# Splitting the feed-forward up products 128 and 64, with two 64-row parts on the two halves of the array

### What is the reference?

```python
n2 = _ln(h, g2, b2)                                   # (x - mean) * rsqrt(var + eps) * g2 + b2
ffn = jax.nn.gelu(n2 @ W1 + bf1, approximate=False) @ W2 + bf2
return h + ffn
```

### What was edited?

The features are split 128 and 64 instead of 96 and 96. The 64 upper features exist twice, on partitions 0 to 63 and 64 to 127: in `W1` (loaded twice), in `n2` (normalized twice, so that the transposes give both copies) and in `g2`. For tiles 0 to 3 the full 128-row products of a tile in bank U0 and one in U1 are issued, and then their two 64-row products, the first on the upper rows of the array and the second on the lower, each into its own bank. Tiles 4 and 5 use a 128-row product and a 64-row product on partitions 0 to 63. The bias row is gone: the bias is a column now (`bias1`, computed at the start by twelve one-column products) and is added by gelu, which therefore is called once per tile, six times per image instead of three. The two first up groups are one call now, which waits at its beginning for `c_out` too.

```diff
--- before.py
+++ after.py
@@ -1154,16 +1154,18 @@
 
     KA, KB1 = HF + 2, HF + 1
     W = {n: halves(KA, D) for n in ("Wk", "Wv", "Wq", "Wo", "Wmq")}
-    W1 = halves(KB1, F)
+    W1 = take(2 * F).rearrange("p (f n) -> p f n", f=2)
     W2 = take(FT * D).rearrange("p (t n) -> p t n", t=FT)
     Wm1 = [take(D)[0:KA] for _ in range(2)]
     Wm0 = W["Wmq"][0:HF, 0]
     brow = {n: take(D)[HF:KA] for n in ("bk", "bv", "bq", "bm")}
-    bf1row = take(F)[HF:KB1]
+    bf1, bias1 = take(FT), take(FT)
+    b2col = take(2)
     bf2 = take(D)
     ident = take(128)
-    bmat, b2mat = halves(HF, KA), halves(HF, KB1)
-    gcol = {n: take(2)[0:HF] for n in ("g1c", "b1c", "g2c", "b2c")}
+    bmat = halves(HF, KA)
+    gcol = {n: take(2)[0:HF] for n in ("g1c", "b1c")}
+    g2col = take(2)
     slots = take(TOPK)[0:TC]
     slot_of = take(1)[0:HF]
     own = take(4 * HQ + H1)[0:HF]
@@ -1190,11 +1192,11 @@
     hc, hd = ring(TC, D), ring(TC, D)
     nn = ring(TC, KA + HF)
     n0, res, rb, hh, oo = ring(TC, D), ring(TC, D), ring(TC, D), ring(TC, D), ring(TC, D)
-    n2 = halves(TC, D + 1)
+    n2 = halves(TC, 2 * 128)
     st, mv = halves(TC, 6), halves(TC, 2)
     ve, rs = take(2)[0:TC], take(2)[0:TC]
     nT, kT, vv = ring(KA, NT), ring(HF, NT), ring(TC, D)
-    n2T = halves(KB1, NT)
+    n2T = take(2 * NT).rearrange("p (f n) -> p f n", f=2)
     slotrow = [take(NT)[0:HF] for _ in range(2)]
     sel, selT = ring(TC, TOPK + 1), [take(NT)[0:HF] for _ in range(2)]
     nsel = halves(KA, TOPK + 1)
@@ -1229,8 +1231,8 @@
     c_n2T_ps, c_n2T, c_down, c_out = sems("c_n2T_ps", "c_n2T", "c_down", "c_out")
     c_up, c_g = sems("c_up0", "c_up1", "c_up2"), sems("c_g0", "c_g1", "c_g2")
     mm, tr = nc.tensor.matmul, nc.tensor.transpose
-    VECTORS = 14 + 4
-    WEIGHTS = 7 + 1
+    VECTORS = 12 + 4 + 2
+    WEIGHTS = 7 + 3
 
     def live(i):
         return 0 <= i < nimg
@@ -1284,15 +1286,15 @@
         def _(pe):
             def weight_rows():
 
-                pe.wait_ge(row_ready, 6)
+                pe.wait_ge(row_ready, 4)
                 pe.wait_ge(weights_loaded, 16 * WEIGHTS)
                 for n, name in enumerate(("Wk", "Wv", "Wq", "Wmq")):
                     for f in range(2):
                         mm(psum[0:KA, n, 0:D], bmat[:, f], W[name][0:HF, f], start=(f == 0), stop=(f == 1))
-                for e in range(2):
-                    for f in range(2):
-                        t = mm(psum[0:KB1, 4 + e, 0:F // 2], b2mat[:, f], W1[0:HF, f, e * F // 2:(e + 1) * F // 2],
-                               start=(f == 0), stop=(f == 1))
+                for e in range(FT):
+                    cols = slice(e * 128, (e + 1) * 128)
+                    mm(psum[:, 4, e:e + 1], W1[:, 0, cols], b2col[:, 0:1], start=True, stop=False)
+                    t = mm(psum[:, 4, e:e + 1], W1[:, 1, cols], b2col[:, 1:2], start=False, stop=True)
                 t.then_inc(w_psum, 1)
 
             def router_in():
@@ -1348,20 +1350,30 @@
                                ident[0:TC, 0:TC])
                 t.then_inc(a_nT_ps, 1)
 
-            def c_upward(i, n):
-                if n == 0:
-                    pe.wait_ge(c_n2T, i + 1)
-                    after(pe, c_g[2], i)
-                if n == 1:
-                    after(pe, c_out, i)
-                if n == 2:
-                    pe.wait_ge(c_g[0], i + 1)
+            def c_upward(i):
+
+                pe.wait_ge(c_n2T, i + 1)
+                after(pe, c_g[2], i)
+                after(pe, c_out, i)
                 for e in range(2):
-                    o = psum[:, (U0, U1, U0)[n], e * NT:(e + 1) * NT]
-                    cols = slice((2 * n + e) * 128, (2 * n + e + 1) * 128)
-                    mm(o, W1[0:HF, 0, cols], n2T[0:HF, 0], start=True, stop=False)
-                    t = mm(o, W1[:, 1, cols], n2T[:, 1], start=False, stop=True)
-                t.then_inc(c_up[n], 1)
+                    for t in (e, 2 + e):
+                        mm(psum[:, U0 + t // 2, e * NT:(e + 1) * NT], W1[:, 0, t * 128:(t + 1) * 128], n2T[:, 0],
+                           start=True, stop=False)
+                    for half in range(2):
+                        t, rows = 2 * half + e, slice(64 * half, 64 * half + 64)
+                        ins = mm(psum[:, U0 + half, e * NT:(e + 1) * NT], W1[rows, 1, t * 128:(t + 1) * 128], n2T[rows, 1],
+                                 start=False, stop=True)
+                        if e == 1:
+                            ins.then_inc(c_up[half], 1)
+
+            def c_upward_last(i):
+                pe.wait_ge(c_g[0], i + 1)
+                for t in range(4, 6):
+                    mm(psum[:, U0, t % 2 * NT:(t % 2 + 1) * NT], W1[:, 0, t * 128:(t + 1) * 128], n2T[:, 0],
+                       start=True, stop=False)
+                    ins = mm(psum[:, U0, t % 2 * NT:(t % 2 + 1) * NT], W1[0:64, 1, t * 128:(t + 1) * 128], n2T[0:64, 1],
+                             start=False, stop=True)
+                ins.then_inc(c_up[2], 1)
 
             def a_keys(i, r):
                 pe.wait_ge(a_nT, i + 1)
@@ -1428,7 +1440,7 @@
                 after(pe, c_n2T, i)
                 for f in range(2):
                     for c in range(2):
-                        t = tr(psum[0:KB1, TB, f * NT + c * TC:f * NT + (c + 1) * TC], n2[:, c, f * HF:f * HF + KB1],
+                        t = tr(psum[:, TB, f * NT + c * TC:f * NT + (c + 1) * TC], n2[:, c, f * 128:(f + 1) * 128],
                                ident[0:TC, 0:TC])
                 t.then_inc(c_n2T_ps, 1)
 
@@ -1460,13 +1472,12 @@
                 if live(d): d_mix(d, r)
                 if live(d): d_scatter(d, r)
                 if live(a): a_turn(a, r)
-                if live(c): c_upward(c, 0)
-                if live(c): c_upward(c, 1)
+                if live(c): c_upward(c)
                 if live(a): a_keys(a, r)
                 if live(a): a_values(a, r)
                 if live(a): a_gather(a, r)
                 if live(b): b_turn(b)
-                if live(c): c_upward(c, 2)
+                if live(c): c_upward_last(c)
                 if live(a): a_query(a)
                 if live(b): b_weigh(b, 1 - r)
                 if live(d): d_turn(d)
@@ -1480,7 +1491,7 @@
             sa, cp = nc.scalar.activation, nc.scalar.copy
             vectors = [(gcol[name], io[name]) for name in gcol]
             vectors += [(brow[name][1:2], io[name].rearrange("(o n) -> o n", o=1)) for name in brow]
-            vectors += [(bf1row, io["bf1"].rearrange("(o n) -> o n", o=1)), (ident, io["ident"]),
+            vectors += [(b2col, io["b2s"]), (g2col, io["g2s"]), (bf1, io["bf1s"]), (ident, io["ident"]),
                         (W["Wo"][HF:KB1, 1], io["bo"].rearrange("(o n) -> o n", o=1)),
                         (slots, io["slots"]), (slot_of, io["slot_of"]), (own, io["own"]),
                         (bf2, io["bf2"].partition_broadcast(128)), (brow1, io["b1"].partition_broadcast(NI)),
@@ -1490,7 +1501,8 @@
                 act.dma_start(dst, src).then_inc(vectors_loaded, 16)
             split = "(f p) n -> p f n"
             weights = [(W[name][0:HF], io[name].rearrange(split, p=HF)) for name in ("Wk", "Wv", "Wq", "Wo")]
-            weights += [(W["Wmq"][0:HF], io["Wm"].rearrange(split, p=HF)), (W1[0:HF], io["W1"].rearrange(split, p=HF)),
+            weights += [(W["Wmq"][0:HF], io["Wm"].rearrange(split, p=HF)), (W1[:, 0], io["W1"][0:128, :]), (W1[0:64, 1], io["W1"][128:D, :]),
+                        (W1[64:128, 1], io["W1"][128:D, :]),
                         (W2, io["W2"].rearrange("(t p) n -> p t n", t=FT)), (Wm1[0][0:HF], io["Wm"][HF:D, :])]
             assert len(weights) == WEIGHTS
             for dst, src in weights:
@@ -1517,8 +1529,10 @@
             def c_gelu(i, n):
                 act.wait_ge(c_up[n], i + 1)
                 after(act, c_down, i)
-                sa(gT[:, 2 * n:2 * n + 2, :], psum[:, (U0, U1, U0)[n], 0:2 * NT].rearrange("p (e n) -> p e n", e=2),
-                   ACT.Gelu).then_inc(c_g[n], 1)
+                for e in range(2):
+                    t = sa(gT[:, 2 * n + e, :], psum[:, (U0, U1, U0)[n], e * NT:(e + 1) * NT], ACT.Gelu,
+                           bias=bias1[:, 2 * n + e:2 * n + e + 1])
+                t.then_inc(c_g[n], 1)
 
             def a_take_k(i, r):
                 act.wait_ge(a_k_ps, i + 1)
@@ -1543,7 +1557,7 @@
             def d_take_n2T(i):
                 act.wait_ge(c_n2T_ps, i + 1)
                 after(act, c_up[2], i)
-                cp(n2T, psum[0:KB1, TB, 0:2 * NT].rearrange("p (f n) -> p f n", f=2)).then_inc(c_n2T, 1)
+                cp(n2T, psum[:, TB, 0:2 * NT].rearrange("p (f n) -> p f n", f=2)).then_inc(c_n2T, 1)
 
             def b_take_output(i):
                 act.wait_ge(b_wo_ps, i + 1)
@@ -1605,7 +1619,7 @@
                 pool.wait_ge(b_res, i + 1)
                 after(pool, c_out, i - 1)
                 g.tensor_tensor(rb[r], res[r], hh[r], ALU.add).then_inc(d_rb, 1)
```

(20 more changed lines are left out.)

### What did one profiled run look like?

How to read it: one execution, slowest core, us unless ns; L and a number is a source line. 1 busy time by engine, 2 the same in 40 slices (tenths; PEclk the granted TensorE clock), 3 DMA queues, 4 the chain that set the end, 5 groups by cost and what they waited for, 6 DMA issues and landing times. The chain is left out here.

```text
span 4669.4 us, 86393 instructions
## 1 busy us (share of the span) xinstructions
PE 4492.3 (96%) x30956; PEld 4346.0 (93%) x30956; DVE 2608.9 (56%) x7195; ACT 1708.7 (37%) x5603; POOL 1078.7 (23%) x1429
## 2 busy tenths in 40 slices
PE   6979999999999999999999999999769999999999
PEld 6969999999999999999999999998759999999999
DVE  3117656757666665675675666657534444444444
ACT  0013433333334344344333333433124444444443
POOL 0002222222222222222222222212112222223222
PEclk9979999999999999999999999999879999999999
DMA  7723211211111121121121111111111101111010
GB/s 216 223 70 68 45 35 27 45 34 36 32 42 41 24 46 33 23 53 35 27 45 35 35 35 34 36 25 29 35 43 28 28 28 29 32 28 28 28 28 22
DMA packets 242834, 208.72 MB, mean 45 GB/s; under 512 B 52677, under 2 KB 228602, under 8 KB 242049
## 3 DMA queue, kind: packets, MB, share of 16 engines
q1 hardware_dynamic: 223634, 187.01, 16.7%
q10 hardware_dynamic: 17740, 11.93, 0.8%
q0 software_dynamic: 1056, 4.45, 0.4%
HBM read 134.94 MB, written 68.36 MB: 44 GB/s over the span
## 5 line engine op out<-in xcount | busy, mean ns | idle before, releaser
L943 POOL TENSOR_TENSOR arena<-arena 98x392 f32<-98x392 f32 x768 | 645.7, 841 | 2295.3 <-DVE arena L995 2295.3
L878 ACT ACTIVATE arena<-banks,arena 98x196 f32<-98x196 f32 x1536 | 637.9, 420 | 1176.2 <-DVE arena L990 1174.1
L763 PE MATMUL banks<-sb_kx,arena 96*98 96x196 f32 x3072 | 645.1, 332 | 8.0 <-DVE sb_kx L986 6.1
L793 PE MATMUL banks<-arena,sb_vx 98*96 98x196 f32 x3072 | 642.4, 332 | 0.4 <-ACT arena L887 0.4
L990 DVE TENSOR_REDUCE arena<-banks 98x2 f32<-98x392 f32 x768 | 430.7, 561 | 334.2 <-PE banks L763 322.1
L763 PEld LDWEIGHTS banks<-sb_kx,arena 96*98 96x98 f32 x3072 | 471.8, 166 | 18.5 <-DVE sb_kx L986 7.0
L793 PEld LDWEIGHTS banks<-arena,sb_vx 98*96 98x96 f32 x3072 | 445.0, 165 | 6.0 <-issue 0.5
L1000 DVE COPY arena<-banks 98x392 f32<-98x392 f32 x768 | 425.8, 554 | 4.7 <-PE banks L772 3.9
L983 DVE COPY arena<-banks 64x196 f32<-64x196 f32 x384 | 135.9, 354 | 503.4 <-PE banks L747 503.4
L772 PE MATMUL banks<-sb_ident,arena 98*98 98x98 f32 x3072 | 389.7, 249 | 11.5 <-DVE arena L1000 6.6
L746 PE MATMUL banks<-arena,sb_qkv_lo 96*128 96x196 f32 x1536 | 385.0, 331 | 0.5 <-ACT arena L866 0.5
(11 more groups left out here) (235 smaller groups left out, 8208.3 us busy)
## 6 DMA issues: line engine op xcount, KB each, us to landing
arena<-in_xI SPq DMA_DIRECT2D x72, 384.0 KB, 4.7
bias_rows<-arena SPq DMA_DIRECT2D x32, 588.0 KB, 4.2
arena<-bias_rows SPq DMA_DIRECT2D x256, 73.5 KB, 2.7
sum_rows<-arena SPq DMA_DIRECT2D x256, 73.5 KB, 2.5
arena<-sum_rows SPq DMA_DIRECT2D x64, 294.0 KB, 4.0
arena<-h_attended SPq DMA_DIRECT2D x128, 147.0 KB
arena<-h_by_class SPq DMA_DIRECT2D x224, 72.0 KB
h_attended<-arena SPq DMA_DIRECT2D x64, 147.0 KB
```

Of the source, the lines that this page charges most:

```text
L763: t = mm(psum[0:TC, L0 + k % 2, c * NT:(c + 1) * NT], qx[0:KQ, h, c * TC:(c + 1) * TC], kx[0:KQ, h, :], start=True, stop=True)
L793: t = mm(psum[0:KQ, bank_of(pair_use(u)), (k % 2) * NT:(k % 2 + 1) * NT], vx[0:TC, kc, k % H1, :], pT[0:TC, k % 2, kc, :], start=(kc == 0) ...
L878: e = nc.scalar.activation(prob[0:TC, k % 3, c, :], psum[0:TC, L0 + k % 2, c * NT:(c + 1) * NT], ACT.Exp, bias=nmax[0:TC, k % 3, c:c + 1], ...
L943: tt(pr, pr, prec[0:TC, k % 3].rearrange("p (c o) -> p c o", o=1).broadcast_to([TC, 2, NT]), ALU.mult).then_inc(prob_ok, 1)
```

### How fast was the old version?

| | |
|---|---|
| time, median of 3 runs | 4676.91 us (4676.35 to 4679.08) |
| the profiled execution | 4671.19 us, span 4669.4 us |
| TensorE matmul busy | 4492.3 us, 96% |
| TensorE weight load busy | 4346.0 us, 93% |
| VectorE busy | 2608.9 us, 56% |
| ScalarE busy | 1708.7 us, 37% |
| GpSimd busy | 1078.7 us, 23% |
| granted TensorE clock, mean | 0.976 of full speed |

### Faster or slower?

Change in run time: +1.3%.

The kernel after takes 4733.16 us (4728.63 to 4746.46, four runs) against 4676.63 us, a ratio of 1.0127 with a 95% interval of 1.0105 to 1.0149: slower by 57 us. The profiled execution spans 4730.0 us, 60.6 us more than the one of before.

A forecast was written before the change was run, and what follows sets the result against it. TensorE was taken as the only limit in the feed-forward steps, 200.00 of 200.00 us busy. From 4677 us, 21 us off for pairs and 5 us on for transposes gave about 4661 us, range 4630 to 4745.

The forecast's parts named there:

- the strongest way to the other side: Feed-forward steps: TensorE empties at eight full/half-height switches per image, 0.16 us each, 82 us; about 4743 us; chance a third.
- One hidden record per pair: Feed-forward up products: side by side, each 64-row pair hides one record, not two; 21 us off in all.
- 5 us for wider transposes: Feed-forward transposes of n2: loading 128 columns instead of 97 adds about 18 ns to each of four, 5 us in all.
- Gelu, normalizations and setup at nothing: Feed-forward steps: six gelu calls instead of three, two extra normalizations and setup fit other engines' slack, costing nothing.

### Why was the prediction wrong?

The main cause of the 57 us is that TensorE stops at every change (a switch) between products of 64 rows and products of 96 to 128 rows: 0.189 us each time, eight times per image, 0.189 x 8 x 64 = 97 us. Two pairs of 64-row products running side by side gave back 0.325 x 2 x 64 = 42 us. The difference is 55 us. The prices come from step times: 18.95 us with all products made full height, 20.46 us with eight switches and all 64-row products on rows 0 to 63, where none can run beside another, and 19.81 us after the change, with the pairs. With all products of full height, and the rest of the change left in, the kernel took 4676.38 us, level with the kernel before (ratio 0.9999).

**The forecast of 4661 us, faster, left the switches out of the sum.** This is the step that failed. The prediction named them as the strongest way to the other side and priced them near: 0.16 us each, 82 us, about 4743 us in all; measured were 0.189 us each and 4733.16 us. It gave them a third of the chances, because no row of the kernel before showed a change of height. That 4743 us came so close is in part luck: the switches were 15 us too cheap in it, the gain of the pairs 21 us too small, and 5 us stood there for wider transposes that cost nothing. The 0.16 us were read from how far the records of a product, whose ends are modelled, overlap the next; that is not what a switch turned out to consist of. With the same products in an order that has four switches fewer, a step was 0.73 us shorter (19.81 to 19.08 us); with six fewer, the single 64-row products of the last two tiles being made full height as well, it was 1.12 us shorter (18.69 us). So the cost goes with the number of changes, not of half-height products.

The records show what a switch consists of. After a full product that starts at 4199.93 us and streams for two records of 0.167 us, its columns are all in at 4200.27 us. The weight load for the 64-row product starts only at 4200.37 us, and the second record of that product at 4200.64 us, so its first began to stream at 4200.47 us. That is about 0.10 us in which neither columns nor weights go in, which I read as the engine emptying, and about 0.10 us of weight load that nothing covers; ends and starts inside a product are modelled, so the split is less sure than the sum. In the stream of the kernel before, the next weights load while a product runs: the weight load is busy for 199.15 of 200 us there, and for 179.84 us after the change. The Trainium skill, "TensorEngine Tiling (Array Packing)", Key Properties, states that a change of tiling mode, not just of tile, drains the engine. The traces agree: changes of height carry a pause of 0.23 us before the weight load, and from rows 0 to 63 to rows 64 to 127, inside a pair, there is none.

**One hidden record per pair, 21 us: mis-sized by half.** The prediction argued that matmuls go in order, so only one of a product's two records could run beside one of the next product's. With all 64-row products on rows 0 to 63 of the array a step took 0.65 us more than with the pairs: 0.325 us per pair, or a whole product, both records, and 42 us for 64 images. (The kernel took 4783.34 us, 50 us more; the other 8 us are not in the steps, and its first ones ran at a lower clock.) The Trainium skill, "TensorEngine Tiling (Array Packing)", Theoretical Speedup, has up to twofold where a dimension is 64 or less; the pairs here come close to it, with 0.325 us saved of the 0.333 us that the second product would take.

**5 us for wider transposes: nothing.** The prediction read the 79 ns of each record of another, small product (the gather, 98 columns of weights and 30 moving) as the time of its weight load, and scaled that to the 128 columns of the transposes. The four transposes of n2 took 0.33 us after the change and 0.34 us before. What bounds the gather records is therefore not shown to be a load time in proportion to the columns.

**Gelu, normalizations and setup at nothing: right in the steps, short at the end.** With all products of full height a step took 18.95 us against 18.98 us before, though ScalarE made six gelu calls and VectorE two more normalizations. At the end, where no other image fills TensorE, its waits for gelu come to light: from the start of the last logit product to the end of the span that kernel took 41.2 us against 38.3 us, and TensorE waited for ScalarE 2.4 us in it against 0.7 us. The kernel after the change took 45.0 us. Of the 6.7 us more than before, 2.9 us are therefore the waits and the rest of what was added. Another 3 x 0.86 = 2.6 us are an estimate for the switches less the pairs of the last three images, from the steps of 19.81 and 18.95 us. And the last down products took 1.4 us longer at a granted clock of 0.50 between 4721 and 4724 us (first the kernel with all products of full height, then the kernel after the change):

```profile
4662.78 4.11 PE L1452 MATMUL banks<-arena 128*98 128x192 f32 x24 [0.92 <-ACT arena L1532]
```
```profile
4721.39 5.47 PE L1452 MATMUL banks<-arena 128*98 128x192 f32 x24 [0.92 <-ACT arena L1533]
```

### What carries over to other kernels?

Packing two 64-row products onto the two halves of the array made the two take the time of one, but each entry into and exit from half-height work cost 0.19 us, more than half a product of 196 columns (0.33 us). A pair that stands alone would lose: two switches, 0.38 us, against the 0.325 us that it gives back (an estimate from these prices; no run had a single pair). So collect all half-height products of a stretch into one run, and pad single ones, that have no partner, to full height with zero weights: with the pairs of tiles 0 to 3 in one run and the last two tiles padded, the kernel took 4660.39 us, which turned a loss of 57 us into a gain of 16 us. A product of 64 rows alone among full ones is no cheaper than a full one and pays two switches. This order does not need two accumulations open in one bank at a time: the second tile of a bank begins with its half-height product and ends with its full one.

### What was not expected of the hardware?

Both records of two float32 products on different halves of the array ran side by side (0.65 us per step for two pairs, of 0.667 us possible). The stop at a switch does not lower the busy share of TensorE, 200.00 of 200.00 us; it shows in the distance between starts, in the busy time of the weight load (199.15 us before, 179.84 us after) and in the pause before the weight load, 0.23 us at each switch.
